# Key projections of two masked cross-attention layers: four column strips or the whole array, and their place in the order

## What was changed

The three key pieces of group g+2 get new places in the order of a masked group: behind the scores of pairs 0, 1 and 2, instead of ahead of the second and the last half of `values` in pair 0 and of the second in pair 2. And where that group is masked, each piece is one matmul with 128 weight columns instead of four with 32 each. The bank assignment in `banks` follows the new order.

```diff
     if g + 2 < G:
-        for i, (j, gap) in enumerate(((0, 2), (0, 4), (2, 2))):
+        for i, (j, gap) in enumerate(((0, 1), (1, 1), (2, 1))):
             put(j, gap, ("K", g + 2, i))
...
+            def mm_whole(out_, weights_, moving):
+
+                return mm(out_, weights_, moving, start=True, stop=True)
+
...
-                    last = by_columns(ps[:, bk, 0:KP], kvw[:, l, 0:D], ctxT[:, g % 3, i * KP:(i + 1) * KP])
+                    project = mm_whole if g >= 2 and (g - 2) // B in MASKED else by_columns
+                    last = project(ps[:, bk, 0:KP], kvw[:, l, 0:D], ctxT[:, g % 3, i * KP:(i + 1) * KP])
```

## What the kernel has to compute

```python
x = x + _L1_xattn_ref(_layernorm(x), ctx_1024, ctx_1024, mask_BxSxS2_bf0, ...)
# inside:
K = split_heads(key @ W_K)              # 1500 x 128 per sequence
scores = einsum('bhqd,bhkd->bhqk', Q, K) / sqrt(8)
attn = softmax(where(mask, -inf, scores))
out = einsum('bhqk,bhkd->bhqd', attn, V)
```

## Where the time went without the edit

| | |
|---|---|
| median of 3 runs | 1142.69 us (1137.59 to 1144.26) |
| profiled execution | 1146.05 us, its span 1144.2 us |
| PE busy (matmul) | 1041.4 us, 91% |
| PE weight loads busy | 727.1 us, 64% |
| DVE (VectorE) busy | 716.2 us, 63% |
| ACT (ScalarE) busy | 623.1 us, 54% |
| row maxima of masked S pieces, L1495 | 384, mean 675 ns |
| high halves of keys, L1148 | 96, mean 677 ns |
| low halves of keys, L1478 | 96, mean 732 ns |
| exps, L1169 | 384, mean 917 ns |

### One profiled run, no edit

How to read it: one execution, slowest core, us unless ns; L and a number is a source line. 1 busy time by engine, 2 the same in 40 slices (tenths; PEclk the granted TensorE clock), 3 DMA queues, 4 the chain that set the end, 5 groups by cost and what they waited for, 6 DMA issues and landing times.

```text
span 1144.2 us, 46276 instructions
## 1 busy us (share of the span) xinstructions
PE 1041.4 (91%) x20606; PEld 727.1 (64%) x20606; DVE 716.2 (63%) x1829; ACT 623.1 (54%) x836; POOL 222.9 (19%) x180
## 2 busy tenths in 40 slices
PE   6899999659988999999997799999989799999898
PEld 2477767536764676666675366666656467778577
DVE  7778866363147877783314688778386688787212
ACT  3577668333325776677231477777702377778442
POOL 4621110130003121102001624332000321210000
PEclk9899999868998999999999899999999999999999
DMA  5534324800231667777321256677410213331011
GB/s 175 171 83 105 105 80 109 191 1 16 87 87 34 141 152 172 168 171 185 90 91 74 57 108 172 152 181 175 118 48 1 83 44 98 85 97 44 2 56 46
DMA packets 45747, 115.96 MB, mean 101 GB/s; under 512 B 11039, under 2 KB 15100, under 8 KB 45420
## 3 DMA queue, kind: packets, MB, share of 16 engines
q1 hardware_dynamic: 45548, 112.99, 39.1%
HBM read 46.58 MB, written 0.23 MB: 41 GB/s over the span
## 4 chain that ended last, share of the span: by engine, by line
PE 72%; DVE 10%; issue 10%; ACT 4%; POOL 4%; POOLq 0%; DVEq 0%; ACTq 0%
PE ps L762 33%; PE ps L919 10%; PE ps L1054 7%; PE ps L902 7%; PE ps L1038 6%; DVE mx_part L1499 3%; PE ps L754 2%; PE ps L880 1%; ACT probs L1169 1%; DVE y L1690 1%; PE ps L1009 1%; DVE big L1429 1%; DVE klo L1478 1%; ACT big L1240 1%; POOL rstd L645 1%
## 5 line engine op out<-in xcount | busy, mean ns | idle before, releaser
L1169 ACT ACTIVATE probs<-ps 125x896 f32<-125x896 f32 x384 | 348.5, 917 | 150.2 <-PE ps L762 89.8
L762 PE MATMUL ps<-khi,qn 128*32 128x500 f16 (+1 forms) x2880 | 273.3, 380 | 21.8 <-DVE mx_part L1499 5.7
L1495 DVE CUSTOM_DVE_ANT_0 masked_scores<-ps,mask_q 112x500 bf16<-112x500 f32 x384 | 242.3, 675 | 73.2 <-PE ps L762 70.4
L919 PE MATMUL ps<-probs,v_aug 125*18 125x112 f32 x6144 | 272.0, 261 | 2.2 <-issue 1.7
L1499 DVE TENSOR_REDUCE mx_part<-ps 128x1 f32<-128x500 f32 x336 | 210.5, 670 | 72.0 <-PE ps L762 71.7
L919 PEld LDWEIGHTS ps<-probs,v_aug 125*18 125x18 f32 x6144 | 175.7, 99 | 75.0 <-issue 40.1
L762 PEld LDWEIGHTS ps<-khi,qn 128*32 128x32 f16 (+1 forms) x2880 | 80.8, 94 | 90.2 <-DVE mx_part L1495 38.6
L762 PE MATMUL ps<-qb,kq 97*32 97x224 f16 x3072 | 117.0, 263 | 5.6 <-issue 5.5
L762 PE MATMUL ps<-ctxT,kvw 128*32 128x500 f32 (+1 forms) x776 | 100.5, 595 | 10.6 <-DMA xb<-in_xb 8.1
L762 PE MATMUL ps<-kvw,ctxT 128*32 128x128 f32 (+1 forms) x3072 | 104.5, 275 | 2.2 <-DVE mx_part L1495 0.8
L902 PE MATMUL ps<-qb,kq 125*128 125x112 f16 x1536 | 96.2, 215 | 4.3 <-ACT probs L1169 2.2
(11 more groups left out here) (242 smaller groups left out, 1054.5 us busy)
## 6 DMA issues: line engine op xcount, KB each, us to landing
ctxT<-in_ctxT SPq DMA_DIRECT2D x32, 750.0 KB, 6.9
kq<-khi SPq DMA_DIRECT2D x128, 187.5 KB, 4.2
weights<-in_moe SPq DMA_DIRECT2D x24, 512.0 KB, 3.8
kq<-khi SPq DMA_DIRECT2D x128, 93.8 KB, 2.4
kq<-klo SPq DMA_DIRECT2D x64, 187.5 KB, 4.1
kq<-mask_q SPq DMA_DIRECT2D x32, 328.1 KB
kq<-klo SPq DMA_DIRECT2D x64, 93.8 KB, 2.5
xw<-in_xw SPq DMA_DIRECT2D x4, 448.0 KB, 4.8
```

Source lines behind the costliest of these rows:

```text
L762: last = mm(out_[m:m + n], weights_[:, m:m + n], moving, start=start, stop=stop)
L919: last = mm(ps[32 * j:32 * j + VW, BANK_PV, r * T:(r + 1) * T], v_aug[0:KK, g % 2, kt, t8, :], probs[0:KK, n % N_PROBS, t8 * T:(t8 + 1) * ...
L1169: A(probs[0:KK, n % N_PROBS, :].rearrange("p (a c) -> p a c", a=2), ps[0:KK, 2 * k:2 * k + 2, 0:448], ACT.Exp).then_inc(exp_done, 1)
L1495: V.tensor_tensor_reduce(out=masked_scores[:, i % 2, :], in0=ps[0:w, bk, 0:KP], in1=mask_q[:, g % 2, k * KP:(k + 1) * KP], scale=1.0, scal ...
```

## Expected

The matmul engine bounds the masked layers, VectorE close behind; 4 us from waits (0.25 us a group, 16 groups) and 1 us from streaming, taken off 1142.7, give about 1138 us, 8 times in 10 within 1129 to 1146.

## Timing with the edit

Change in run time: +2.4%.

| | before | after |
|---|---|---|
| median | 1143.47 us (4 runs, 1137.59 to 1147.16) | 1169.87 us (4 runs, 1169.51 to 1171.31) |
| ratio | 1 | 1.0238, 95% interval 1.0193 to 1.0283 |
| profiled execution, its span | 1146.05, 1144.2 us | 1170.03, 1168.2 us |

A forecast was written before the change was run, and what follows sets the result against it.

The forecast's parts named there:

- What bounds the kernel there: Masked layers: the matmul engine is the bound, busy 135.69 of 140 us; VectorE, busy 110.30, comes close behind in places.
- The streaming cost: Key pieces in masked layers: one whole-array matmul takes 0.84 us against 0.86, saving about 1 us over 48 pieces.
- The place: Key pieces behind scores of pairs 0, 1, 2: most of the 0.37 us wait goes, 0.25 us a group, 4 us.
- The way to the other side: Second key piece feeds VectorE nothing, delays pair 1's second exp; scores wait 0.4 us in 16 groups: 1149 us (slower: 0.12).

## Afterwards

### Why the prediction was wrong

The forecast was 1138 us, a gain of 5 us within 1129 to 1146; the kernel took 1169.87 us, 26 us more than before (1143.47).

**The main cause.** The new place of the key pieces: with the places changed alone and the matmuls as before, the kernel took 1161.75 us against 1145.07, 17 of the 26 us. In pairs 0 to 2 of a masked group VectorE is nearly as loaded as the matmul engine (10.80 of 11.66 us), and all side work shares three PSUM banks. A key piece keeps the matmul engine busy for 0.86 us without giving VectorE a row maximum; that time is only of use while S pieces written before it are unread, because their banks come back meanwhile. Straight behind the scores there are hardly any: in pair 2 VectorE idles 1.01 us, gets two S pieces at once, and the next ones start at its 0.60 us instead of the matmul engine's 0.40. VectorE's idle time in the three pairs rose from 0.73 to 2.09 us a group, as much as the pairs grew (11.71 to 13.08). Moving only the third piece, from behind two S pieces and a half of `values` to straight behind the scores, cost 9 us (1153.59 against 1144.26). The other 8 us of the places were not split between the first and the second piece.

**What bounds the kernel there: half right.** The prediction took the matmul engine as the bound, by its 135.69 of 140 us busy, with VectorE close behind. The average over the layer hid that in pairs 0 to 2 VectorE is busy 93% of the time, and that the two are tied by three banks: the pairs grew by what VectorE's idle time did, with its busy time unchanged (10.80 and 10.81 us).

**The streaming cost: wrong in sign.** The term said that the whole array saves 0.02 us a piece, 1 us in all. With the form changed alone, at the old places, the kernel took 1153.85 us against 1145.07. The 0.75 us of a whole-array matmul came from a chain of such matmuls one behind the other, where nothing switches. Between strips the next instruction came 1.04 us after the piece instead of 0.86, and a piece whose bank was long free started 0.09 us later than before; its weight load took 188 ns against 109 for 32 columns. At the new places the prediction was nearer: straight behind the scores, which run on the whole array too, scores and piece take 1.79 us against 1.75 with the piece in strips, and the changed kernel's pairs 0 to 2 are 0.23 us longer than with the places alone (13.08 against 12.85), about 3 us over 14 groups. The medians of these two kernels lie 8 us apart (1169.87 and 1161.75); where the other 5 us arise stays open. The two halves alone add up to 25.5 us, about the whole change; by the pairs of the traces the form's part at the new places is smaller than that.

**The place: wrong in sign, and this is the step that failed.** The prediction said that most of the wait ahead of the second key piece (0.37 us) would go, since VectorE can catch up behind the scores. It does catch up, and then has nothing to do: the wait was counted as going, and the waits that the move makes at the S pieces behind each key piece were left out of the sum. Where it took 0.25 us a group off, pairs 0 to 2 grew by 1.37. In pair 0, with one key piece fewer, only 0.55 us of the piece's 0.86 were won; the rest turned into waits of the S pieces that no longer had it as cover. The 0.37 us were read as a cost of the key piece, though the S piece that now stands there waits for its bank too (0.20 us at 439.37 in the changed kernel, 0.06 us behind its release). The prediction also had a key piece hold its bank for some 2 us; from its start to the end of its low half it is 3.2 us before and 3.4 after, and in pair 2 of the changed kernel the third key piece waits 0.2 us for the bank of the second.

**The way to the other side: named in half, and too small.** It had two parts. That the high half delays the second exp of pair 1 shows, but small: between 380 and 510 us, some five groups, the weight loads of the scores waited 1.8 us for exps in the changed kernel and 0.2 us before. That the piece "feeds nothing to VectorE while it runs" was the cause, but was priced at 0.4 us a group and 1149 us; pairs 0 to 2 grew by 1.37 us.

**What pace alone doesn't explain.** With the row maxima over half of the keys, which cuts VectorE's work, the change still cost 16 us (1140.26 against 1123.99). A bank is written again 0.93 us after its S piece starts even when VectorE's maxima start 0.34 us apart, and the key piece holds the third bank. With the key pieces in strips behind the S pieces of pairs 0, 1 and 2 the kernel was slow too (1167.05 us, against 1161.75 with them ahead), as the hand-out of banks gave S pieces the banks of key pieces that had not been read (one was away for 3.4 us). With a rule that counts on a longer hold, the order ahead of the S pieces took 1170.97 us and the one behind them 1154.35. So order and hand-out both matter: the order is worth 17 us under the one rule, and costs some 5 us under the other. Even the better pair of the two stays 10 us slower than the kernel before; in a steady group what is left lies in pair 0, which has one key piece instead of two (0.32 us), and in pair 2 (0.31, of which the third key piece's wait for the bank of the second takes 0.2); neither was tried apart.

The Trainium skill, "TensorEngine Tiling (Array Packing)", section PSUM Bottleneck, warns that tiling speeds up the matmul engine but not the reading of PSUM, which may become the bottleneck. The traces agree for pairs 0 to 2: the S pieces in strips can go at 0.40 us with the `values` between them, their maxima at 0.60.

Left open: 3.2 us of the difference between the two traces lie outside the masked attentions. From the last output projection to the end the changed kernel took 73.46 us at a mean granted clock of 0.95, and 70.13 us at 1.00 before, with the same instructions, so the clock is enough to explain them; the other stretches outside cancel (2.8 us less in layer 0, 1.8 more in layer 3). Why it fell at other moments was not tried.

### What to carry to other kernels

Where two engines hand work over through a few buffers, a long operation that fills no buffer for the other engine is cover, and belongs behind operations whose results are unread, not behind a pause in which all was read. The hand-out of the buffers has to be checked with it: under one rule this order gained 17 us here, under another it lost 5. Before a move, list for each item the former owner of its buffer and how long before the start it was released: an item with 1.8 us to spare beside one with 0.06 tells where cover is wasted. And a rate taken from a run of equal matmuls doesn't hold for one between two others of another tiling.

### What the runs showed of the hardware that was not expected

Four fp32 matmuls of 32 weight columns and 500 moving columns side by side keep the engine for 0.86 us. One of 128 weight columns keeps it for 1.04 us between strips, and for 0.99 to 1.00 between whole-array scores and a strip, each from its start to the next start. The whole-array scores start 0.32 us after an S piece in strips (438.02 to 438.34 in the kernel before) that streams for 0.21. They go over into a whole-array piece at little cost: scores and piece together take 1.79 us (436.39 to 438.18 in the kernel after), against 1.75 in strips (0.89 and 0.86).

A bank written by four matmuls that stream for 0.21 us together, and read by a VectorE instruction of 0.42 us, is away for 0.93 us in all (434.47 to 435.40 in the changed kernel with row maxima over half of the keys).
